# Sorted expert blocks in pairs, with the short half of the down product on alternating 64-row halves of TensorE

## The chip, the cores and the metric

One core of one Trainium2 chip runs the whole program. The time is that of one launch in device microseconds. TensorE appears in the profile as PE (matmul) and PEld (weight load); a "q" behind an engine's name is its sequencer, which reads registers, waits for semaphores and issues DMAs. DVE is VectorE, ACT ScalarE, POOL GpSimd, SP SyncE.

## The reference

A decoder layer over 2048 tokens of width 256 (32 sequences of 64): self-attention, cross-attention, and a mixture of experts, each followed by a residual sum and a layer norm. Only the mixture of experts matters here, all in float32:

```python
scores = softmax(x @ gate_w.T)                      # 16 experts
topk_w, topk_ids = top_k(scores, 6); topk_w /= topk_w.sum(-1)
for e in range(16):                                  # w13: 352x256, w2: 256x176 for each expert
    g, u = split(x @ w13[e].T)                       # 176 columns each
    out += combine[:, e] * ((silu(g) * u) @ w2[e].T) # the inner size of this product is 176 = 128 + 48
out += shared expert (inner size 352)
```

## The kernel before

The 2048 tokens are 16 tiles of 128. The first 11 tiles are routed sparsely: each row is scattered by GpSimd into `x_rows`, sorted by expert, each expert's part padded to blocks of 128 rows. This makes at most NS = 81 blocks, and each block belongs to one expert. The other 5 tiles go densely through every expert, partly before and partly after the sorted blocks.

The sorted blocks run between about 549 and 755 us. Block j passes through five engines. SP loads its 128 rows (`load_rows`, L535, three buffers `xg`). TensorE turns them (`turn_rows`, L1135, two transposes), and VectorE copies them to `xgT` (`expert_rows`, L1784). TensorE forms gate and up products, 352 columns, in two accumulating products of 128 rows (`expert_up`, L1141). ScalarE applies silu (`expert_silu`), VectorE multiplies (`expert_gate`, into `hid`, whose columns 176 to 255 are zeros). TensorE turns `hid` in two transposes (`expert_turn`, L1148), and ScalarE copies both halves to `hidT` (`expert_turned`, L1392). TensorE forms the down product, 256 columns, in two accumulating products (`expert_down`, L1154): the first over 128 rows of the inner size, the second also over 128 rows, of which 48 hold data. ScalarE copies the result to `yg` (`expert_out`) and stores it (`keep_rows`).

Which expert a block belongs to is known only at run time. `tables` computes, for every block, where its weights lie in `w13T` and `w2T`; the row `place` holds both lists. `place_of` (L1164) reads one entry into a register of TensorE's sequencer: an address step, a TENSOR_LOAD, a step for the bounds and an assertion, all on line L1166. The products then take their weights at this register's value, with an address step each (FUSED_REGOPS on L1144 and L1159).

The order on each engine is written out by hand. TensorE's (`sparse`, L1168) for block j is: read `place` for the down product of j-1 and for the up product of j+2; down product of j-1; turn `hid` of j; turn the rows of j+3; up product of j+2. The first six blocks are written out (p is j modulo 6), 72 run in a loop of 12 turns of six blocks (L1196), the last three are written out again. Buffers are in threes in SBUF and in twos in PSUM (`eG`, `eH`, `eY`); the two `eY` lie in different banks. A wait for a semaphore stands in the program just ahead of the product that needs it; for `expert_up` it is the one for `xgT` (s_gT), for `expert_down` the ones for `hidT` (s_ehT) and for a free `eY` (s_eyc).

Of the kernel before, what the change touches and what calls it, by code (L numbers as in the profile page):

```python
# [24 lines left out]
I32 = mybir.dt.int32  # L25
# [5 lines left out]
P = 128  # L31
# [42 lines left out]
def layer(nc, x, ctx, wq, wk, wv, wo, gamma, gate_w, w13, w2, sw13, sw2, out):  # L74
    stack = ExitStack()
    with stack:
        def sb(name, shape, dt=F32):
            return stack.enter_context(nc.sbuf_tensor(name, shape, dt))

        def sem(name):  # L80
            return stack.enter_context(nc.semaphore(name))
# [43 lines left out]
        veps3 = [sb(f"veps3{p}", [P, 1]) for p in range(2)]  # L125
        rstd3 = [sb(f"rstd3{p}", [P, 1]) for p in range(2)]
        share = sb("share", [P, T, TOPK])
        place = sb("place", [1, 2 * P], I32)

        second = ExitStack()  # L130

# [77 lines left out]
        owner = sb("owner", [P, E])  # L209
        expert = sb("expert", [P, 1])  # L210
        places = sb("places", [P, 2])

        xg = [sb(f"xg{p}", [P, D]) for p in range(3)]
        xgT = [sb(f"xgT{p}", [P, DC, P]) for p in range(3)]
# [110 lines left out]
        s_placed = sem("s_placed")  # L325
        s_sl = sem("s_sl")
        s_tab = sem("s_tab")
        s_tabp = sem("s_tabp")
        s_place = sem("s_place")
        s_scat = sem("s_scat")  # L330
# [60 lines left out]

        def chunks(w):
            return w.rearrange("(c p) n -> p c n", p=P)

        def row_of(ap, n):

# [65 lines left out]
        def _(sp):  # L462
# [72 lines left out]
            def load_rows(j, p):  # L535
                if not isinstance(j, int) or j >= 3:
                    sp.wait_ge(s_gTp, j - 2)
                n = j * P
                src = x_rows[n:n + P, :] if isinstance(j, int) else x_rows[bass.ds(n, P), :]
                sp.dma_start(xg[p][:, :], src).then_inc(s_xg[p], 16)  # L540

            sp.wait_ge(s_scat, 16 * TS * TOPK)
            for p in range(3):
                load_rows(p, p)
            with sp.Fori(1, NS // 3) as i:
                for p in range(3):
                    load_rows(3 * i + p, p)
            for j in range(NS // 3 * 3, NS):
                load_rows(j, j % 3)

            for n, t in enumerate(ORDER):
                sp.wait_ge(s_fin, n + 1)
# [164 lines left out]
        def _(pe):  # L717
# [423 lines left out]
            def expert_up(j, p, at):  # L1141
                pe.wait_ge(s_gT, j + 1)
                for c in range(DC):
                    mm = pe.matmul(eG[p % 2], xgT[p % 3][:, c, :], w13T[:, :, :, :].rearrange("p e c g -> p (e c g)")[:, bass.ds(at + c * G, G)],  # L1144
                                   start=(c == 0), stop=(c == DC - 1))
                mm.then_inc(s_eg, 1)

            def expert_turn(j, p):  # L1148
                pe.wait_ge(s_eh, j + 1)
                for k in range(2):  # L1150
                    mm = pe.transpose(eH[p % 2][:, k * P:(k + 1) * P], hid[p % 3][:, k * P:(k + 1) * P], ident[:, :])  # L1151
                mm.then_inc(s_ehTp, 1)

            def expert_down(j, p, at):  # L1154
                pe.wait_ge(s_ehT, j + 1)
                if not isinstance(j, int) or j >= 3:
                    pe.wait_ge(s_eyc, j - 2)
                for k in range(2):
                    mm = pe.matmul(eY[p % 2], hidT[p % 3][:, k, :],  # L1159
                                   w2T[:, :, :].rearrange("p e d -> p (e d)")[:, bass.ds(at + k * D, D)],  # L1160
                                   start=(k == 0), stop=(k == 1))
                mm.then_inc(s_ey, 1)

            def place_of(at, j, high):  # L1164
                ap = place[0:1, at + j:at + j + 1] if isinstance(j, int) else place[0:1, bass.ds(j + at, 1)]
                return pe.value_load(ap, min_val=0, max_val=high)  # L1166

            def sparse(j, p, i):  # L1168

                last = isinstance(j, int)  # L1170
                if not last or j >= 1:
                    down_at = place_of(P, j - 1, (E - 1) * 2 * D)
                if not last or j + 2 < NS:
                    up_at = place_of(0, j + 2, (E - 1) * DC * G)
                if not last or j >= 1:
                    expert_down(j - 1, (p - 1) % 6, down_at)
                expert_turn(j, p)
                if not last or j + 3 < NS:
                    turn_rows(j + 3, (p + 3) % 6, i + (p + 3) // 6)
                if not last or j + 2 < NS:  # L1180
                    expert_up(j + 2, (p + 2) % 6, up_at)

            pe.wait_ge(s_place, 1)
            turn_rows(0, 0, 0)
# [3 lines left out]
            down(UPS - 1)  # L1188
            turn_rows(2, 2, 0)
            expert_up(1, 1, place_of(0, 1, (E - 1) * DC * G))  # L1190
            for p in range(6):
                if p == 1:
                    pe.wait_ge(s_sh, EARLY)
                sparse(p, p, 0)
            rounds = (NS - 2) // 6
            with pe.Fori(1, rounds) as i:  # L1196
                for p in range(6):
                    sparse(6 * i + p, p, i)
            for j in range(6 * rounds, NS):
                sparse(j, j % 6, j // 6)  # L1200

            for q in range(UPS, UPS + TAIL):
                up(q, 0)
                if q > UPS:
                    turn_hid(q - 1)
                else:
                    expert_down(NS - 1, (NS - 1) % 6, place_of(P, NS - 1, (E - 1) * 2 * D))
                    pe.wait_ge(s_ehT, NS)
                if q == UPS + 1:
                    pe.wait_ge(s_eyc, NS)  # L1210
                up(q, 1)
                if q > UPS:
                    down(q - 1)
# [5 lines left out]
        def _(act):  # L1219
# [154 lines left out]
            for q in range(FIRST, UPS):  # L1374
                if q in (FIRST + 7, FIRST + 11, FIRST + 15):
                    prepare(EARLY + (q - FIRST - 7) // 4)
                if q == FIRST + 4:
                    score_exp(0, EARLY, 1)
                if q == FIRST + 18:
                    score_exp(EARLY, T, 2)  # L1380
                if q == FIRST + 17:
                    act.wait_ge(s_tabp, 1)
                    act.copy(place[:, :], b0[0:1, 0:2 * P]).then_inc(s_place, 1)
                gate_silu(q, 0)
                turned_hid(q - 1)
                gate_silu(q, 1)

            def expert_silu(j, p):
                act.wait_ge(s_eg, j + 1)
                act.activation(silu[p % 3][:, :], eG[p % 2][:, 0:I], ACT.Silu).then_inc(s_es, 1)  # L1390
# [11 lines left out]
            def keep_rows(j, p):  # L1402
                act.wait_ge(s_eyc, j + 1)
                n = j * P
                dst = y_rows[n:n + P, :] if isinstance(j, int) else y_rows[bass.ds(n, P), :]
                act.dma_start(dst, yg[p % 3][:, :]).then_inc(s_yst[p % 3], 16)

            def sparse(j, p, i):
                last = isinstance(j, int)
                if not last or j + 1 < NS:  # L1410
                    expert_silu(j + 1, (p + 1) % 6)
                if not last or j >= 1:
                    expert_out(j - 1, (p - 1) % 6, i + (p - 1) // 6)
                expert_turned(j, p)
                if not last or j >= 1:
                    keep_rows(j - 1, (p - 1) % 6)

            turned_hid(UPS - 1)
            expert_silu(0, 0)
            for p in range(6):  # L1420
                sparse(p, p, 0)
            rounds = (NS - 2) // 6
            with act.Fori(1, rounds) as i:
                for p in range(6):
                    sparse(6 * i + p, p, i)
            for j in range(6 * rounds, NS):
                sparse(j, j % 6, j // 6)

            for q in range(UPS, UPS + TAIL):
# [11 lines left out]
        def _(dve):  # L1441
# [234 lines left out]
            def tables():  # L1676
# [4 lines left out]
                dve.tensor_scalar(places[:, 0:1], expert[:, :], float(E - 1), float(DC * G), ALU.min, ALU.mult).then_inc(s_tab, 1)  # L1681
                dve.tensor_scalar(places[:, 1:2], expert[:, :], float(E - 1), float(2 * D), ALU.min, ALU.mult).then_inc(s_tab, 1)

            def gate(q, h):
                t, m, _, _ = task(q)
                n = 2 * q + h
                dve.wait_ge(s_si, n + 1)
                if h == 0:
                    if q == 0:
                        dve.wait_ge(s_pad, 5)  # L1690
                    if q >= 2:
                        dve.wait_ge(s_hTp, q - 1)
                for at, i, j in (((0, 0, I),), ((M1, 0, P), (R1, P, I)))[h]:
                    to, gated, others = dhid[q % 2][:, at:at + j - i], dsilu[n % 3][:, i:j], bUp[n % 3][:, I + i:I + j]
                    if m == MS - 1:
                        ins = dve.tensor_tensor(to, others, gated, ALU.mult)
                    else:
                        ins = dve.scalar_tensor_tensor(out=to, in0=others, scalar=comb[:, t - TS, 2 * m + h:2 * m + h + 1],  # L1698
                                                       in1=gated, op0=ALU.mult, op1=ALU.mult)
                ins.then_inc(s_hd, 1)  # L1700
# [169 lines left out]
```

## Time and profile before

| | us |
|---|---|
| median of 3 runs | 876.79 (876.5 to 883.12) |
| the profiled execution, its own time | 876.77 |
| its span, first to last instruction | 875.0 |
| sorted blocks, first to last down product | about 556 to 755 |

The profile is of one execution. Its span is 1.8 us shorter than its time, and the time agrees with the median.

### The profile page before, as it was taken

What the parts mean: (1) busy time and instruction counts of PE and PEld (TensorE: products, weight loads), DVE (VectorE), ACT (ScalarE), POOL (GpSimd) and SP (SyncE); (2) the same over time, 40 slices, a digit from 0 to 9 for tenths busy, and PEclk for the clock granted to TensorE, in tenths of its full rate; (3) what the DMA queues carried; (4) which work ended last, traced back from release to release, by engine and by line L of the source; (5) the groups of instructions that cost most, each with busy time, mean ns of one, the idle gap of its engine ahead of it and who ended that gap; (6) DMA issues with size and microseconds to landing.
All of it is one profiled execution on the core that took longest, in us unless ns stands there. A gap on an engine that the chain in (4) does not pass through costs nothing.

```text
span 875.0 us, 18394 instructions
## 1 busy us (share of the span) xinstructions
PE 830.1 (95%) x5206; PEld 535.9 (61%) x5207; DVE 496.1 (57%) x1254; ACT 379.2 (43%) x777; POOL 257.1 (29%) x486
## 2 busy tenths in 40 slices
PE   5999999989999999998999999999999999999995
PEld 3676777643333333334767777777777777777664
DVE  6666666668888888874865233333233332257663
ACT  2333333466777667775224233333333333322221
POOL 6243333321111111112237775000000000277771
PEclk9999999999999999999999999999999999999998
DMA  8666658842342423400002222233333333233331
GB/s 224 163 157 163 164 145 189 200 102 67 83 93 55 98 65 82 97 5 2 1 31 99 95 105 88 80 102 108 108 102 103 107 108 102 79 99 106 105 106 36
DMA packets 94483, 88.02 MB, mean 101 GB/s; under 512 B 12700, under 2 KB 83052, under 8 KB 94444
## 3 DMA queue, kind: packets, MB, share of 16 engines
q1 hardware_dynamic: 67104, 50.73, 23.8%
q10 hardware_dynamic: 21004, 19.47, 7.5%
q0 software_dynamic: 6336, 17.31, 6.2%
q8 instruction: 22, 0.36, 0.2%
q14 instruction: 17, 0.14, 0.1%
HBM read 51.04 MB, written 36.04 MB: 100 GB/s over the span
## 4 chain that ended last, share of the span: by engine, by line
PE 72%; ACT 6%; DVE 6%; issue 5%; POOL 5%; DMA 3%; SPq 1%; ACTq 0%; DVEq 0%; POOLq 0%
PE bank L1144 11%; PE bank L1067 11%; PE bank L1159 8%; PE bank L859 6%; PE bank L902 6%; ACT arena L1309 5%; POOL back L685 4%; PE bank L1084 4%; PE bank L890 3%; PE bank L733 2%; PE bank L782 2%; PE bank L1138 2%; PE bank L1151 2%; PE bank L1086 2%; PE bank L912 2%
## 5 line engine op out<-in xcount | busy, mean ns | idle before, releaser
L1522 DVE TENSOR_REDUCE nmax<-bank 128x2 f32<-128x512 f32 x256 | 164.8, 685 | 40.2 <-PE bank L859 38.5
L1067 PE MATMUL bank<-w13T,aT_all 128*128 128x352 f32 x448 | 154.9, 469 | 0.0
L685 POOL DMA_INDIRECT back<-y_rows,slot_i x66 | 66.9, 1014 | 221.8 <-DMA y_rows<-yg 203.0
L1309 ACT ACTIVATE arena<-bank 128x1024 f32<-128x1024 f32 x128 | 126.9, 1017 | 7.9 <-PE bank L890 7.6
L1144 PE MATMUL bank<-w13T,xgT 128*128 x324 | 109.5, 461 | 0.1
L1355 ACT ACTIVATE dsilu<-bank 128x176 f32<-128x176 f32 x112 | 35.5, 317 | 149.9 <-PE bank L1067 149.9
L1067 PEld LDWEIGHTS bank<-w13T,aT_all 128*128 128x128 f32 x448 | 80.9, 193 | 27.1 <-issue 1.6
L859 PE MATMUL bank<-ks,qs 128*128 128x512 bf16 x256 | 83.5, 388 | 2.7 <-DVE nmax L1522 2.5
L1159 PE MATMUL bank<-w2T,hidT 128*128 x324 | 83.4, 380 | 0.7 <-ACT hidT L1394 0.6
L902 PE MATMUL bank<-arena,vs 128*32 128x256 f32 x1024 | 78.7, 390 | 2.2 <-ACT arena L1309 0.8
L1790 DVE TENSOR_TENSOR hid<-bank,silu 128x176 f32<-128x176 f32 x81 | 27.7, 342 | 90.3 <-ACT silu L1390 90.3
L1698 DVE SCALAR_TENSOR_TENSOR dhid<-bank,comb,dsilu 128x176 f32<-128x176 f32 (+2 forms) x120 | 36.8, 334 | 69.9 <-ACT dsilu L1355 69.4
L1159 PEld LDWEIGHTS bank<-w2T,hidT 128*128 128x128 f32 x324 | 61.4, 190 | 22.3 <-issue 1.5
L674 POOL DMA_INDIRECT spare<-x_all,slot_i x66 | 64.4, 975 | 30.0 <-issue 19.1
L1144 PEld LDWEIGHTS bank<-w13T,xgT 128*128 128x128 f32 x324 | 55.3, 191 | 17.5 <-issue 0.3
L1786 DVE COPY xgT<-bank 128x256 f32<-128x256 f32 x81 | 34.3, 425 | 48.0 <-PE bank L1138 47.9
L1084 PE MATMUL bank<-w2T,dhidT 128*128 128x256 f32 x224 | 58.6, 385 | 1.6 <-ACT dhidT L1359 1.2
L1390 ACT ACTIVATE silu<-bank 128x176 f32<-128x176 f32 x81 | 25.7, 317 | 77.2 <-PE bank L1144 77.2
L611 POOL CAST nparts<-nmax 128x16 bf16<-128x16 f32 x32 | 6.3, 196 | 175.1 <-DVE nmax L1522 175.1
L859 PEld LDWEIGHTS bank<-ks,qs 128*128 128x128 bf16 x256 | 21.5, 96 | 52.0 <-DVE nmax L1522 29.8
L1084 PEld LDWEIGHTS bank<-w2T,dhidT 128*128 128x128 f32 x224 | 42.4, 193 | 16.9 <-ACT dhidT L1359 2.5
L890 PE MATMUL bank<-qs,ks 51*128 51x256 bf16 x512 | 46.6, 274 | 5.9 <-ACT arena L1309 3.5
(185 smaller groups left out, 1255.5 us busy)
## 6 DMA issues: line engine op xcount, KB each, us to landing
xg<-spare SPq DMA_DIRECT2D x81, 128.0 KB, 2.3
y_rows<-yg ACTq DMA_DIRECT2D x81, 128.0 KB, 2.4
spare<-w2T SPq DMA_DIRECT2D x64, 128.0 KB, 2.3
qs<-spare SPq DMA_DIRECT2D x32, 256.0 KB, 4.2
spare<-w2T SPq DMA_DIRECT2D x64, 96.0 KB, 3.7
ks<-spare SPq DMA_DIRECT2D x32, 192.0 KB, 3.3
aT_all<-in_L_ffn_w ACTq DMA_DIRECT2D x16, 352.0 KB
w2T<-in_ctx SPq DMA_DIRECT2D x32, 64.0 KB, 3.3
```

The lines of the kernel that those rows point to most:

```text
L674: pool.indirect_dma_start(out=x_rows[:, :], out_offset=bass.IndirectOffsetOnAxis(ap=slot_i[:, n:n + 1], axis=0), in_=x1_all[:, t, :], in_o ...
L685: pool.indirect_dma_start(out=back[t % 3][:, k, :], out_offset=None, in_=y_rows[:, :], in_offset=bass.IndirectOffsetOnAxis(ap=slot_i[:, n: ...
L859: pe.matmul(sS[c][:, :], qs[p][:, j, c * P:(c + 1) * P], ks[p][:, :, j, :], start=True, stop=True).then_inc(s_sc, 1)
L890: mm = pe.matmul(sT[k % 2][:, at:at + D], ks[p][rows, r, j, c * P:(c + 1) * P], qs[p][rows, j, :], start=True, stop=True)
L902: mm = pe.matmul(b0[32 * n:32 * n + 32, g * D:(g + 1) * D], vs[p][:, c, b * H + h, :], prob2[:, h // 2, h % 2, c, :], start=(c == 0), stop ...
L1067: mm = pe.matmul(bUp[n % 3], aT_all[:, t, c, :], w13T[:, 2 * m + h, c, :], start=(c == 0), stop=(c == DC - 1))
L1084: pe.matmul(bY, dhidT[:, h, :], w2T[:, 4 * m + 2 * h, :], start=(begin and h == 0), stop=False)
L1144: mm = pe.matmul(eG[p % 2], xgT[p % 3][:, c, :], w13T[:, :, :, :].rearrange("p e c g -> p (e c g)")[:, bass.ds(at + c * G, G)], start=(c = ...
L1159: mm = pe.matmul(eY[p % 2], hidT[p % 3][:, k, :], w2T[:, :, :].rearrange("p e d -> p (e d)")[:, bass.ds(at + k * D, D)], start=(k == 0), s ...
L1309: act.activation(prob2[:, k, :, :, :].rearrange("p h c q -> p (h c q)"), sT[k % 2][:, :], ACT.Exp, scale=SCALE).then_inc(s_ex, 1)
L1522: dve.tensor_reduce(nmax2[b][:, h % DC, :, h // DC], sS[h % DC][:, :].rearrange("p (r f) -> p r f", r=2), AX.X, ALU.max, negate=True).then ...
L1698: ins = dve.scalar_tensor_tensor(out=to, in0=others, scalar=comb[:, t - TS, 2 * m + h:2 * m + h + 1], in1=gated, op0=ALU.mult, op1=ALU.mult)
```

## The change

Blocks are taken in pairs on TensorE and ScalarE. For the pair j, j+1 TensorE's order becomes: read `place` for the down products of j-2 and j-1; the 128-row part of both; the 48-row part of j-2 on rows 0 to 47 and of j-1 on rows 64 to 111; read `place` for the up products of j+2 and j+3; turn `hid` of j; turn rows of j+3; up product of j+2; turn `hid` of j+1; turn rows of j+4; up product of j+3. So that the odd block's 48 rows of `hidT` come out on rows 64 to 111, its second transpose takes columns 64 to 191 of `hid` instead of 128 to 255. Its weights must lie on the same rows: SP reads `place` too and copies them, 48 rows of 1 KB, from `w2T` into one of three new buffers `w_rest`, for every odd block; TensorE waits for that copy (s_wr).

```diff
+            def load_rest(j, p):
+                if not isinstance(j, int) or j >= 6:
+                    sp.wait_ge(s_ey, j - 5)
+                at = sp.value_load(place_at(1, j), min_val=0, max_val=(E - 1) * 2 * D)
+                k = I - P
+                sp.dma_start(w_rest[p // 2][HALF:HALF + k, :],
+                             w2T[0:k].rearrange("p e d -> p (e d)")[:, bass.ds(at + D, D)]).then_inc(s_wr[p // 2], 16)
+            def step3(j, p):
+                load_rows(j, p % 3)
+                if p % 2 and (not isinstance(j, int) or j >= 2):
+                    load_rest(j - 2, (p - 2) % 6)
...
-                for k in range(2):
-                    mm = pe.transpose(eH[p % 2][:, k * P:(k + 1) * P], hid[p % 3][:, k * P:(k + 1) * P], ident[:, :])
+                for k, at in ((0, 0), (1, P - HALF * (p % 2))):
+                    mm = pe.transpose(eH[p % 2][:, k * P:(k + 1) * P], hid[p % 3][:, at:at + P], ident[:, :])
...
+            def down_main(j, p, at):
                 pe.wait_ge(s_ehT, j + 1)
-                if not isinstance(j, int) or j >= 3:
-                    pe.wait_ge(s_eyc, j - 2)
...
+                if not isinstance(j, int) or j >= 2:
+                    pe.wait_ge(s_eyc, j - 1)
+                pe.matmul(eY[p % 2], hidT[p % 3][:, 0, :], w2T_flat[:, bass.ds(at, D)], start=True, stop=False)
+            def down_rest_low(j, p, at):
+                k = I - P
+                pe.matmul(eY[p % 2], hidT[p % 3][0:k, 1, :], w2T_flat[0:k, bass.ds(at, D)], start=False,
+                          stop=True).then_inc(s_ey, 1)
+            def down_rest_high(j, p):
+                k = HALF + I - P
+                pe.matmul(eY[p % 2], hidT[p % 3][HALF:k, 1, :], w_rest[p // 2][HALF:k, :], start=False,
+                          stop=True).then_inc(s_ey, 1)
...
             def sparse(j, p, i):
...
+                    main0 = place_of(1, j - 2, (E - 1) * 2 * D)
+                    main1 = place_of(1, j - 1, (E - 1) * 2 * D)
+                    p0, p1 = (p - 2) % 6, (p - 1) % 6
+                    down_main(j - 2, p0, main0)
+                    down_main(j - 1, p1, main1)
+                    pe.wait_ge(s_wr[p1 // 2], 16 * (i + (p - 1) // 6 + 1))
+                    down_rest_low(j - 2, p0, main0 + D)
+                    down_rest_high(j - 1, p1)
...
+                    up0 = place_of(0, j + 2, (E - 1) * DC * G)
+                    up1 = place_of(0, j + 3, (E - 1) * DC * G)
                 expert_turn(j, p)
                     turn_rows(j + 3, (p + 3) % 6, i + (p + 3) // 6)
-                    expert_up(j + 2, (p + 2) % 6, up_at)
+                    expert_up(j + 2, (p + 2) % 6, up0)
+                    expert_turn(j + 1, p + 1)
+                    turn_rows(j + 4, (p + 4) % 6, i + (p + 4) // 6)
+                    expert_up(j + 3, (p + 3) % 6, up1)
...
             def sparse(j, p, i):          # ScalarE
+                    expert_out(j - 2, (p - 2) % 6, i + (p - 2) // 6)
                     expert_out(j - 1, (p - 1) % 6, i + (p - 1) // 6)
                 expert_turned(j, p)
+                    keep_rows(j - 2, (p - 2) % 6)
+                    expert_silu(j + 2, (p + 2) % 6)
+                    expert_turned(j + 1, p + 1)
                     keep_rows(j - 1, (p - 1) % 6)
+                    expert_silu(j + 3, (p + 3) % 6)
```

The loops of TensorE, ScalarE and SP still take six blocks a turn. VectorE's order is unchanged. The last block, number 80, has no partner and its 48 rows run alone.

## Rows read from the trace of the kernel before

**Rows 1.** The page, first part: busy us, share of the span, instructions.

```profile
PE 830.1 (95%) x5206; PEld 535.9 (61%) x5207; DVE 496.1 (57%) x1254; ACT 379.2 (43%) x777; POOL 257.1 (29%) x486
```

**Rows 2.** Busy time by engine, clock, DMA share and GB/s in the sorted stage.

```profile
555.90:755.00 199.10, 198.51 (x955) 152.58 (x956) 60.06 (x157) 77.18 (x241) 0.00 (x0) 1.00 0.34 102
```

**Rows 3.** Order of time, PE, two blocks: start, length, line, passes.

```profile
650.43 1.03 PE L1159 MATMUL bank<-w2T,hidT 128*128 x4
651.29 0.38 PE L1151 MATMUL bank<-ident,hid 128*128 128x128 f32 x2
651.51 0.38 PE L1138 MATMUL bank<-ident,xg 128*128 128x128 f32 x2
651.73 1.35 PE L1144 MATMUL bank<-w13T,xgT 128*128 x4
652.92 1.03 PE L1159 MATMUL bank<-w2T,hidT 128*128 x4
```

**Rows 4.** Order of time, 64-row products in the first stage (L771, L752).

```profile
59.69 1.14 PE L771 MATMUL bank<-w2T 64*128 64x256 f32 x8
60.66 1.03 PE L752 MATMUL bank<-w2T 64*128 64x256 f32 x8
61.62 0.52 PE L799 MATMUL bank<-ident,aT_all 88*128 88x88 f32 x4
```

**Rows 5.** Line L1166, all reads of `place`: ns min/median/max, first and last start.

```profile
L1166 PEldq TENSOR_LOAD <-place x162: 294/302/555, 548.7 to 751.8; - x162
```

**Rows 6.** The sequencer through one block, by line: L1144, L1166, L1157, L1159.

```profile
L1144 PEldq FUSED_REGOPS  x2: 42/44/46, 650.3 to 650.4; - x2
...
L1166 PEldq FUSED_REGOPS  x4: 42/98/151, 650.6 to 651.8; - x4
L1166 PEldq TENSOR_LOAD <-place x2: 297/298/298, 650.7 to 651.4; - x2
L1166 PEldq SEQ_ASSERT  x2: 18/18/18, 651.2 to 652.0; - x2
...
L1157 PEldq EVENT_SEMAPHORE  x2: 51/51/51, 649.7 to 652.1; - x2
...
L1159 PEldq FUSED_REGOPS  x2: 42/46/51, 652.2 to 652.3; - x2
```

**Rows 7.** The sequencer at the loop's end, line L1196.

```profile
L1196 PEldq FUSED_REGOPS  x12: 68/68/68, 565.8 to 730.3; - x12
...
L1196 PEldq COMPARE_BRANCH  x12: 76/208/208, 580.9 to 744.9; - x12
```

**Rows 8.** An early written-out block: reads of `place`, then weight loads and products.

```profile
L1166 PEldq TENSOR_LOAD <-place x2: 296/300/305, 554.5 to 555.1; - x2
...
555.86 0.73 PEld L1159 LDWEIGHTS bank<-w2T,hidT 128*128 128x128 f32 x4 [0.65 <-issue]
...
555.87 1.12 PE L1159 MATMUL bank<-w2T,hidT 128*128 x4
```

**Rows 9.** Order of time, one block, all engines: turned rows, their copy, ScalarE's work.

```profile
653.12 0.32 ACT L1390 ACTIVATE silu<-bank 128x176 f32<-128x176 f32 x1 [0.97 <-PE bank L1144]
653.47 0.34 DVE L1790 TENSOR_TENSOR hid<-bank,silu 128x176 f32<-128x176 f32 x1 [1.11 <-ACT silu L1390]
...
654.00 0.38 PE L1138 MATMUL bank<-ident,xg 128*128 128x128 f32 x2
654.06 0.37 ACT L1400 COPY yg<-bank 128x256 f32<-128x256 f32 x1 [0.63 <-PE bank L1159]
...
654.33 0.38 ACT L1394 COPY hidT<-bank 128x256 f32<-128x256 f32 x1
654.42 0.42 DVE L1786 COPY xgT<-bank 128x256 f32<-128x256 f32 x1 [0.61 <-PE bank L1138]
```

**Rows 10.** DMA issues: KB each, us to landing; and SP's issue of one.

```profile
xg<-spare SPq DMA_DIRECT2D x81, 128.0 KB, 2.3
...
w2T<-in_ctx SPq DMA_DIRECT2D x32, 64.0 KB, 3.3
...
L540 SPq DMA_DIRECT2D xg<-spare x6: 333/333/334, 642.1 to 654.6; - x6
```

More of the change, by code:

```diff
@@ L127, in layer @@
         share = sb("share", [P, T, TOPK])
-        place = sb("place", [1, 2 * P], I32)
+        place = sb("place", [1, 2, P], I32)
         second = ExitStack()
@@ L211, in layer @@
         places = sb("places", [P, 2])
+        w_rest = [sb(f"w_rest{p}", [P, D]) for p in range(3)]
         xg = [sb(f"xg{p}", [P, D]) for p in range(3)]
@@ L327, in layer @@
         s_tab = sem("s_tab")
+        s_wr = sems("s_wr", 3)
         s_tabp = sem("s_tabp")
@@ L393, in chunks, with place_at @@
             return w.rearrange("(c p) n -> p c n", p=P)
+        def place_at(k, j):
+            row = place[0:1, :, :].rearrange("o k n -> o (k n)")
+            return row[:, k * P + j:k * P + j + 1] if isinstance(j, int) else row[:, bass.ds(j + k * P, 1)]
         def row_of(ap, n):
@@ L540, in load_rows @@
                 sp.dma_start(xg[p][:, :], src).then_inc(s_xg[p], 16)
-            sp.wait_ge(s_scat, 16 * TS * TOPK)
[L543 to L549, printed above, removed]
+            def load_rest(j, p):
[9 more added lines that the diff above has]
+                    load_rest(j - 2, (p - 2) % 6)
+            sp.wait_ge(s_place, 1)
+            sp.wait_ge(s_scat, 16 * TS * TOPK)
+            for p in range(6):
+                step3(p, p)
+            with sp.Fori(1, NS // 6) as i:
+                for p in range(6):
+                    step3(6 * i + p, p)
+            for j in range(NS // 6 * 6, NS):
+                step3(j, j % 6)
+            load_rest(NS - 2, (NS - 2) % 6)
             for n, t in enumerate(ORDER):
@@ L1149, in expert_turn @@
                 pe.wait_ge(s_eh, j + 1)
-                for k in range(2):
-                    mm = pe.transpose(eH[p % 2][:, k * P:(k + 1) * P], hid[p % 3][:, k * P:(k + 1) * P], ident[:, :])
+                for k, at in ((0, 0), (1, P - HALF * (p % 2))):
+                    mm = pe.transpose(eH[p % 2][:, k * P:(k + 1) * P], hid[p % 3][:, at:at + P], ident[:, :])
                 mm.then_inc(s_ehTp, 1)
-            def expert_down(j, p, at):
+            w2T_flat = w2T[:, :, :].rearrange("p e d -> p (e d)")
@@ L1155, in expert_down @@
+            def down_main(j, p, at):
                 pe.wait_ge(s_ehT, j + 1)
-                if not isinstance(j, int) or j >= 3:
-                    pe.wait_ge(s_eyc, j - 2)
[L1158 to L1166, printed above, removed]
+                if not isinstance(j, int) or j >= 2:
+                    pe.wait_ge(s_eyc, j - 1)
+                pe.matmul(eY[p % 2], hidT[p % 3][:, 0, :], w2T_flat[:, bass.ds(at, D)], start=True, stop=False)
@@ new lines, in down_rest_low, with place_of @@
+            def down_rest_low(j, p, at):
[6 more added lines that the diff above has]
+                          stop=True).then_inc(s_ey, 1)
+            def place_of(k, j, high):
+                return pe.value_load(place_at(k, j), min_val=0, max_val=high)
@@ L1168, in sparse @@
             def sparse(j, p, i):
                 last = isinstance(j, int)
-                if not last or j >= 1:
-                    down_at = place_of(P, j - 1, (E - 1) * 2 * D)
+                if not last or j >= 2:
+                    main0 = place_of(1, j - 2, (E - 1) * 2 * D)
[6 more added lines that the diff above has]
+                    down_rest_high(j - 1, p1)
@@ L1173, in sparse @@
                 if not last or j + 2 < NS:
-                    up_at = place_of(0, j + 2, (E - 1) * DC * G)
-                if not last or j >= 1:
-                    expert_down(j - 1, (p - 1) % 6, down_at)
+                    up0 = place_of(0, j + 2, (E - 1) * DC * G)
+                if not last or j + 3 < NS:
+                    up1 = place_of(0, j + 3, (E - 1) * DC * G)
                 expert_turn(j, p)
@@ L1180, in sparse @@
                 if not last or j + 2 < NS:
-                    expert_up(j + 2, (p + 2) % 6, up_at)
+                    expert_up(j + 2, (p + 2) % 6, up0)
+                if not last or j + 1 < NS:
+                    expert_turn(j + 1, p + 1)
+                if not last or j + 4 < NS:
+                    turn_rows(j + 4, (p + 4) % 6, i + (p + 4) // 6)
+                if not last or j + 3 < NS:
+                    expert_up(j + 3, (p + 3) % 6, up1)
             pe.wait_ge(s_place, 1)
@@ L1190, in _ @@
             expert_up(1, 1, place_of(0, 1, (E - 1) * DC * G))
-            for p in range(6):
-                if p == 1:
+            for p in range(0, 6, 2):
+                if p == 2:
                     pe.wait_ge(s_sh, EARLY)
                 sparse(p, p, 0)
-            rounds = (NS - 2) // 6
+            rounds = (NS - 3) // 6
             with pe.Fori(1, rounds) as i:
-                for p in range(6):
+                for p in range(0, 6, 2):
                     sparse(6 * i + p, p, i)
-            for j in range(6 * rounds, NS):
+            for j in range(6 * rounds, NS, 2):
                 sparse(j, j % 6, j // 6)
@@ L1206, in _ @@
                 else:
-                    expert_down(NS - 1, (NS - 1) % 6, place_of(P, NS - 1, (E - 1) * 2 * D))
+                    main0 = place_of(1, NS - 1, (E - 1) * 2 * D)
+                    down_main(NS - 1, (NS - 1) % 6, main0)
+                    down_rest_low(NS - 1, (NS - 1) % 6, main0 + D)
                     pe.wait_ge(s_ehT, NS)
@@ L1382, in _ @@
                     act.wait_ge(s_tabp, 1)
-                    act.copy(place[:, :], b0[0:1, 0:2 * P]).then_inc(s_place, 1)
+                    act.copy(place[:, :, :].rearrange("o k n -> o (k n)"), b0[0:1, 0:2 * P]).then_inc(s_place, 1)
                 gate_silu(q, 0)
@@ L1409, in sparse @@
                 last = isinstance(j, int)
-                if not last or j + 1 < NS:
-                    expert_silu(j + 1, (p + 1) % 6)
-                if not last or j >= 1:
+                if not last or j >= 2:
+                    expert_out(j - 2, (p - 2) % 6, i + (p - 2) // 6)
                     expert_out(j - 1, (p - 1) % 6, i + (p - 1) // 6)
                 expert_turned(j, p)
-                if not last or j >= 1:
+                if not last or j >= 2:
+                    keep_rows(j - 2, (p - 2) % 6)
+                if not last or j + 2 < NS:
+                    expert_silu(j + 2, (p + 2) % 6)
+                if not last or j + 1 < NS:
+                    expert_turned(j + 1, p + 1)
+                if not last or j >= 2:
                     keep_rows(j - 1, (p - 1) % 6)
+                if not last or j + 3 < NS:
+                    expert_silu(j + 3, (p + 3) % 6)
             turned_hid(UPS - 1)
             expert_silu(0, 0)
-            for p in range(6):
+            expert_silu(1, 1)
+            for p in range(0, 6, 2):
                 sparse(p, p, 0)
-            rounds = (NS - 2) // 6
+            rounds = (NS - 3) // 6
             with act.Fori(1, rounds) as i:
-                for p in range(6):
+                for p in range(0, 6, 2):
                     sparse(6 * i + p, p, i)
-            for j in range(6 * rounds, NS):
+            for j in range(6 * rounds, NS, 2):
                 sparse(j, j % 6, j // 6)
```

## The prediction

> **What bounds the kernel now.** I read the page first: PE is busy 830 of 875 us, every other engine under 62% [rows 1]. Then the stage that the change touches, from the first to the last of its down products: PE 198.5 of 199.1 us, at the full granted clock, VectorE 60, ScalarE 77, DMA a third [rows 2]. So TensorE alone sets this stage. The order of time shows how: a block takes 652.92 - 650.43 = 2.49 us, and its pieces adjoin. Down product 0.86, turn of `hid` 0.22, turn of rows 0.22, up product 1.19 [rows 3]. The down product is four passes (two for each float32 product), so 0.86 / 4 = 0.216 a pass, whether 128 or 48 rows hold data. A pair now costs 4.97 us.
>
> A second thing must be read, because no busy column counts it: TensorE's sequencer. It reads `place` twice a block, and while it does, it hands over no later product. A TENSOR_LOAD takes 302 ns in the median [rows 5]. With its address step, bounds step and assertion it is 0.75 us: the two assertions of a block start at 651.2 and 652.0, and the durations add to 46 + 300 + 151 + 18 = 515 ns, so some 60 ns lie between any two [rows 6]. From the moment the sequencer passes the wait for `xgT` of one block (650.3) to the address step of the next down product (652.2) it takes 1.9 us, 1.5 of them for the two reads [rows 6]. TensorE does not notice today, since at 650.3 it still has up to the end of the up product at 652.92 to do, 2.6 us [rows 3]. Where this lead is missing it does notice: in the first written-out blocks the reads start at 554.5 and 555.1, the down product's weights are loaded only at 555.86, and the weight loads sat idle for 0.65 us, put down to "issue" [rows 8].
>
> **The change, part by part. (1) TensorE's own work.** Of a pair's eight down passes, four become two steps of two if the halves run together. In the first stage the kernel already issues 64-row float32 products on alternating halves: eight passes on L771 begin at 59.69, eight on L752 at 60.66, the next full-height product at 61.62 [rows 4]. One after the other, eight would take 1.73 us; they take 0.97 and 0.96. Four steps are 0.864, so the way in costs 0.10 and the way out 0.10. A pair's last parts then take 2 x 0.216 + 0.20 = 0.63 in place of 0.86, and its whole work 4.97 - 0.23 = 4.74 us. Bounds: 4.54 if the 0.20 is hidden, 5.17 if nothing overlaps; I take 4.74, whose row is the same kind of product. The Trainium skill ("TensorEngine Tiling (Array Packing)", Key Properties) says that changing the tiling mode drains TensorE, which speaks against a change that goes in and out once per pair. The trace agrees, with 0.20 us for both; without that rule this part would be worth 0.43 a pair.
>
> **(2) TensorE's sequencer.** The number of reads stays at four a pair, but they move. Two stand ahead of the four down parts, two between these parts and the turn of `hid` of j. Behind the second two wait turn, rows j+3, and everything later. While they are read, TensorE has only what was handed over before: the two main parts and the two rests, 0.86 + 0.63 = 1.49 us. The sequencer needs from the address step of the first main part: the second part's waits and address (0.2, as the steps from 652.1 to 652.3 [rows 6]), the new wait for s_wr and the low part's address (0.2, the same steps), the step behind it (0.1), two reads (1.5) [rows 6]: 2.0 us. Its lead at the main parts is too small to cover the rest, so the turn is late by some 0.5 us less that lead.
>
> Late turns cost only if they come round again, and they do. The rows j+3 are turned right behind that turn, VectorE copies them to `xgT`, and the sequencer waits for this copy before the up product of j+3, the last thing ahead of the next pair's reads. The circle, in us:
> - wait for `xgT` passed to the address of the first main part: 1.9 [rows 6]
> - to the end of the second reads: 2.0, as above
> - handing over to the first pass: 0.15 (0.10 for weights that were not loaded ahead: four passes of the late down product took 1.12, usually 1.03 [rows 3, 8]; the other 0.05, from the address step, is an estimate)
> - turn of `hid` 0.22 [rows 3]; turn of rows to the end of the copy: 654.00 to 654.84, 0.84 [rows 9]
> - the sequencer sees it: 0.04, an estimate below one of its steps [rows 6]
>
> The sum is 5.15. Once in three pairs the loop's end adds its branch and two steps, 0.31 [rows 7] (one step's length is taken like the others) plus gaps, less a step that is replaced: 0.38, so 0.13 a pair. This makes 5.28 us against 4.97 now: TensorE waits for its sequencer, and part 1 is lost in that wait. Bounds: 5.1 if the new waits cost half, 5.7 if each first read of two takes near its maximum of 0.555 [rows 5]. I take 5.28, as both reads of the block shown took 297 to 298 ns [rows 6] and the median over all 162 is 302 [rows 5].
>
> **(3) The written-out blocks.** Their reads lack the address step, 555.1 - 554.5 = 0.6 [rows 8], so the circle is about 4.7, even with part 1. Three pairs ahead of the loop and two behind it gain at most 0.2 each; I count -0.6 for all.
>
> **(4) The copy of weights.** SP gets, once a pair, a wait for a down product that is over five blocks old, a read of 0.75 (as on TensorE, no row of SP has one) and a DMA of 48 KB to issue (0.33) [rows 10]; behind it waits the next `load_rows`. Two row loads and this make under 2.5 us of SP in 5. The copy lands in 2.3 to 3.3 us (128 KB of rows, 64 KB of context [rows 10]), and is issued two pairs, some 10 us, before its use. Cost nothing, covered by these 10 us; if they were gone, TensorE would stand for up to 3.3 + 0.75 + 0.33 = 4.4 a pair. DMA is at 0.34 [rows 2]; 48 KB on top of the 512 KB a pair moves now add a tenth of it.
>
> **(5) ScalarE and VectorE.** The same 2 x (0.32 + 0.37 + 0.38) and 2 x (0.34 + 0.42) us a pair [rows 9], far below 5. The two copies to `yg` now follow each other, so `hidT` of j is ready about 0.4 later; the main part of j needs it half a pair later. Nothing.
>
> **Sum.** The loop has 72 blocks, 36 pairs: 36 x 0.31 = +11.2; the written-out pairs -0.6; together +10.6 on the profiled execution's 876.8, which is also the median: 887 us.
>
> **The rivals.** *TensorE bound, the change does what it is for:* 4.74 a pair, 40 x -0.23 = -9, 867.6 us. For it speak the tiled rows of the first stage and that the reads' number is unchanged. It needs the circle under 4.74: four reads at 0.61 in place of 0.75, or a lead that I overlook. *The same with way in and out hidden:* 4.54, 40 x -0.43 = -17, 859.6; only if the circle is also under 4.54. The same page's table (Theoretical Speedup) names 2x for a short dimension of up to 64 rows; the 16 passes of the first stage reached 3.46 / 1.93 = 1.8. *Nearly even:* the circle comes out at 4.75 to 5.05, because the new waits merge with address steps: 869 to 880. *Heavier:* reads at the upper bound, 5.7 a pair, 36 x 0.73 = +26, 903. *The halves do not run together* (5.17): under the circle of 5.28 this changes nothing, so it is no case of its own.
>
> **How the numbers follow.** Forecast (circle of 5.1 to 5.5, 881 to 896) 0.55; nearly even 0.18; TensorE bound 0.13; hidden 0.07; heavier 0.07. The range 866 to 899 leaves out the hidden case and most of the heavier one, 0.12 together. About 1%, 868.0 to 885.6, is what a measurement of this kernel can tell from no change. Slower: 0.41 of the forecast's 0.55 and the heavier case, 0.48. Faster: the hidden case and half of the TensorE-bound one that lies on the edge, rounded up to 0.15. Same: the rest, 0.37.
>
> **What would show it.** In the stage PE falls from 99.7% to about 91% busy, with one idle stretch of about 0.4 us per pair ahead of the turn of `hid` of j, ended by "issue"; the first passes there are longer by 0.1. The period of a pair is 5.3 us, and the sequencer stands still at the wait for `xgT`. The rests show two passes within some ns of each other. If instead PE stays gapless at 4.7, the sequencer's steps between the products cost less than I take them for. If PE idles at the rests on s_wr, the copy is late and part 4 is wrong.

## The result, and the profile after

The changed kernel takes 892.55 us, the median of four runs (888.07 to 894.52), against 877.49 us before (four runs, 876.5 to 883.12): a ratio of 1.0164, with an interval from 1.0127 to 1.0201. It is slower by some 15 us, clear of the spread. The profiled execution took 888.07 us, with a span of 886.3, 11.3 more than before.

The page's first part has the same busy time for TensorE as before and a longer span [rows 1]. The window over the sorted stage (columns as in rows 2) shows where the rest lies:

```profile
PE 830.1 (94%) x5206; PEld 509.4 (57%) x5207; DVE 491.3 (55%) x1254; ACT 377.5 (43%) x777; POOL 257.6 (29%) x486
```

```profile
556.40:765.00 208.60, 197.01 (x939) 125.32 (x939) 56.16 (x153) 73.90 (x236) 0.00 (x0) 1.00 0.34 104
```

PE is busy 197.0 of 208.6 us, where it was gapless [rows 2], at the same full clock. The period of a pair in the loop, from one turn of `hid` of the even block to the next, is 5.35 us in the mean of 36 pairs (the loop takes three pairs a round; in the median they take 5.20, 5.07 and 5.84, with the loop's end in the third); before it was 4.97. So the loop took 192.7 us in place of 179.0, +13.7. The written-out pairs gained 0.15 ahead of the loop and 0.56 behind it. The stages ahead, which the change leaves as they are, were 1.8 shorter in this execution. Together that is the span's +11.3, within 0.1.

The order of time on PE through one pair of the changed kernel (start, length, line, passes), to be held against rows 3:

```profile
640.38 1.03 PE L1181 MATMUL bank<-w2T,hidT 128*128 x4
641.34 0.48 PE L1185 MATMUL bank<-w2T,hidT 48*128 x1
641.35 0.48 PE L1190 MATMUL bank<-w_rest,hidT 48*128 48x256 f32 x1
641.66 0.38 PE L1185 MATMUL bank<-w2T,hidT 48*128 x1
641.66 0.38 PE L1190 MATMUL bank<-w_rest,hidT 48*128 48x256 f32 x1
642.16 0.43 PE L1172 MATMUL bank<-ident,hid 128*128 128x128 f32 x2
642.43 0.38 PE L1159 MATMUL bank<-ident,xg 128*128 128x128 f32 x2
642.65 1.35 PE L1165 MATMUL bank<-w13T,xgT 128*128 x4
...
644.27 1.35 PE L1165 MATMUL bank<-w13T,xgT 128*128 x4
645.75 0.91 PE L1181 MATMUL bank<-w2T,hidT 128*128 x3
```

The halves do what they are meant to: the low part (L1185) and the high part (L1190) start within 10 ns, and the next two 0.32 later. But two joints are open. The turn (L1172) comes 0.50 after the last step, 0.20 more than in the kernel with shorter reads (below). The next main part (645.75) comes 1.48 after the start of the up product, where 1.19 is the rule [rows 3], 0.29 late. Over the 36 pairs the turn is late by 0.335 in the mean and the main part by 0.094. The two are not alike. The turn is late in all three pairs of a round, by 0.55 in the first, 0.31 in the second and 0.18 in the third (medians). The main part is late only in the first, right behind the loop's end, by 0.30, and the pair that begins at 645.75 is such a one. In the other two it is on time, as here, 1.18 after the start of the up product:

```profile
650.11 1.35 PE L1165 MATMUL bank<-w13T,xgT 128*128 x4
651.29 1.03 PE L1181 MATMUL bank<-w2T,hidT 128*128 x4
```

What the turn waits for stands in the sequencer's rows of that pair (lines, ns min/median/max, first to last start):

```profile
L1194 PEldq FUSED_REGOPS  x4: 37/101/151, 640.7 to 641.9; - x4
L1194 PEldq TENSOR_LOAD <-place x2: 299/304/310, 640.8 to 641.5; - x2
L1194 PEldq SEQ_ASSERT  x2: 18/18/18, 641.3 to 642.1; - x2
```

and in the order of time of PEld and VectorE beside them (the bracket gives the idle time ahead and what ended it):

```profile
642.15 0.20 PEld L1172 LDWEIGHTS bank<-ident,hid 128*128 128x128 f32 x2 [0.51 <-issue]
...
642.85 0.42 DVE L1839 COPY xgT<-bank 128x256 f32<-128x256 f32 x1 [1.57 <-PE bank L1159]
```

The second pair of reads starts at 640.7, once the rests are handed over, and its last assertion runs at 642.1; the turn's weights are loaded at 642.15. TensorE's last product started at 641.66. The rows turned next reach `xgT` at 642.85 + 0.42 = 643.27, and the sequencer takes its address steps for the up product behind that wait at 643.3. It has stood there for 0.86 us (0.75 in the mean of the 36 pairs). Then come the loop's branch, the next pair's reads and, late, its main part:

```profile
L1238 PEldq COMPARE_BRANCH  x1: 207/207/207, 643.7 to 643.7; - x1
...
L1194 PEldq TENSOR_LOAD <-place x2: 300/300/300, 644.1 to 644.8; - x2
```

Over the stage the chain repeats, as the view of waits of 556.4 to 765 shows (us in total, times, longest):

```profile
PEld bank L1172 <- issue: 31.6, 79, 0.9
PEld bank L1181 <- issue: 15.8, 38, 0.7
PEld bank L1185 <- issue: 13.3, 40, 0.3
PE bank L1172 <- issue: 8.6, 24, 0.5
```

No engine is listed as waiting for `w_rest`. Its copy (columns as in rows 10):

```profile
w_rest<-w2T SPq DMA_DIRECT2D x40, 48.0 KB, 1.9
```

### The profile page after: what moved, and what is told of

Read it like the earlier page. It is cut to its first block, busy times and chain, and to the rows that moved or that the text cites. A ratio compares the mean times of both kernels' runs of the same rounds, so it can differ in the third digit from the quotient of the medians.

```text
span 886.3 us, 18573 instructions
## 1 busy us (share of the span) xinstructions
PE 830.1 (94%) x5206; PEld 509.4 (57%) x5207; DVE 491.3 (55%) x1254; ACT 377.5 (43%) x777; POOL 257.6 (29%) x486
## 4 chain that ended last, share of the span: by engine, by line
PE 72%; issue 6%; ACT 6%; POOL 5%; DVE 5%; DMA 4%; SPq 1%; ACTq 0%; POOLq 0%; DVEq 0%
PE bank L1165 11%; PE bank L1088 10%; PE bank L923 6%; PE bank L880 6%; ACT arena L1353 5%; PE bank L1181 4%; PE bank L1105 4%; POOL back L706 4%; PE bank L911 3%; PE bank L754 3%; PE bank L1172 3%; PE bank L1185 3%; PE bank L803 2%; PE bank L1159 2%; PE bank L1107 2%
## 5 line engine op out<-in xcount | busy, mean ns | idle before, releaser
L1088 PE MATMUL bank<-w13T,aT_all 128*128 128x352 f32 x448 | 151.4, 460 | 0.0
L1444 ACT COPY yg<-bank 128x256 f32<-128x256 f32 x81 | 26.3, 375 | 54.9 <-PE bank L1190 54.2
L923 PEld LDWEIGHTS bank<-arena,vs 128*32 128x32 f32 x1024 | 21.2, 108 | 41.6 <-issue 27.3
```

The lines of the kernel that those rows point to most:

```text
L923: mm = pe.matmul(b0[32 * n:32 * n + 32, g * D:(g + 1) * D], vs[p][:, c, b * H + h, :], prob2[:, h // 2, h % 2, c, :], start=(c == 0), stop ...
L1088: mm = pe.matmul(bUp[n % 3], aT_all[:, t, c, :], w13T[:, 2 * m + h, c, :], start=(c == 0), stop=(c == DC - 1))
```

## The experiments

The theory: the order of the reads on TensorE's sequencer makes a circle (reads, turn, rows turned, copy, wait, reads) that is longer than TensorE's work, and it costs all of the loss. The rivals: the switching between full-height and half-height products costs it, or the copy of weights and its wait do. All but one ran in three rounds or more, `four_ahead` in one. Ratios are to the kernel before in the same session (its median 876.19 and 878.1 us).

**The changed kernel again**, with no edit, for the spread.

> The changed kernel once more, for a second profile. Every theory: 888 to 895 us. If the sequencer's circle of waits sets the sorted blocks, a pair in the loop takes 5.37 us as in the first profile, and TensorE's sequencer stands some 0.8 us per pair at the wait for xgT.

890.34 us (888.63 to 894.86), 1.0161 [1.0097, 1.0225]; a pair 5.346. The loss repeats, and the sequencer stands 0.75 us a pair at the wait for `xgT`, near the 0.8 expected.

**One read of the second two moved behind the turn.**

```
-                if not last or j + 3 < NS:
-                    up1 = place_of(0, j + 3, (E - 1) * DC * G)
                 expert_turn(j, p)
...
                 if not last or j + 3 < NS:
+                    up1 = place_of(0, j + 3, (E - 1) * DC * G)
                     expert_up(j + 3, (p + 3) % 6, up1)
```

> The changed kernel with one line moved: the read of place for the up product of j+3 stands just ahead of that product, behind the turned rows of j+4, where the sequencer waits for xgT anyway. Theory of the sequencer's circle: the read's 0.75 us leaves the circle (5.37 - 0.75 = 4.62, under TensorE's own 4.74; with the loop's end about 4.8 to 4.9 a pair), so 36 x 0.5 = 18 us less than the changed kernel: 870 to 876 us. Rival, changing the tiling mode is what costs: no change, 888 to 895. Rival, the weights' copy is late: no change, 888 to 895.

882.0 us (877.89 to 887.88), 1.0053 [1.0016, 1.0091]; a pair 5.13. The gain is 8 us, less than half of the 18 expected. The turn is in time again in all 36 pairs (0.306 after the last product, as in the kernel with shorter reads below), but the first main part is now late by 0.146 in the mean. PE and VectorE of one pair of this kernel in order of time:

```profile
660.90 1.12 PE L1181 MATMUL bank<-w2T,hidT 128*128 x4
...
662.59 0.44 PE L1172 MATMUL bank<-ident,hid 128*128 128x128 f32 x2
662.87 0.38 PE L1159 MATMUL bank<-ident,xg 128*128 128x128 f32 x2
```

```profile
663.29 0.42 DVE L1838 COPY xgT<-bank 128x256 f32<-128x256 f32 x1 [1.78 <-PE bank L1159]
```

and the sequencer's reads that follow:

```profile
L1194 PEldq FUSED_REGOPS  x4: 46/101/151, 664.0 to 665.5; - x4
L1194 PEldq TENSOR_LOAD <-place x2: 300/432/563, 664.1 to 665.2; - x2
L1194 PEldq SEQ_ASSERT  x2: 18/18/18, 664.9 to 665.7; - x2
```

The next main part starts at 666.01. The circle has a second form: TensorE's own down parts 1.69 (660.90 to 662.59), turn 0.28, rows to the end of the copy 0.84 (662.87 to 663.71), to the reads 0.3, the reads 1.7 (one of them took 563 ns), to the product 0.3: 5.11. I had only taken 0.75 off the first form and forgotten that the products themselves come into the circle when the sequencer no longer leads them. The pair shown also has a long read. Such reads recur at the same two places in all 12 rounds of the loop: the first read of the second pair takes 0.54 to 0.72 us, that of the third 0.44 to 0.64. At the usual 0.30 the sum would be 4.85, just under TensorE's own 4.891 (below). By this sum the loss that is left stands with the long reads and, ahead of the first pair, with the loop's end; no run parts the two.

**The same reads, shorter.** The bounds step and the assertion of each read are left out; nothing moves.

```
-                return pe.value_load(place_at(k, j), min_val=0, max_val=high)
+                return nc.values_load(place_at(k, j), engines=[mybir.EngineType.PE], min_val=0, max_val=high,
+                                      skip_runtime_bounds_check_because="tables() caps the expert at E - 1")
```

> The changed kernel, whose reads of place on TensorE leave out the bounds step and the assertion (0.15 + 0.02 us and two gaps, 0.28 of 0.75 us); the same values are read. Theory of the sequencer's circle: 5.37 - 4 x 0.28 = 4.25, so TensorE's own work sets the pair, 4.74 us: 892 - 36 x 0.63 = about 868 us (865 to 872), idle of PE in the stage under 1%. Rivals, tiling mode or late copy: 888 to 895, as no product and no wait for data is touched.

873.99 us (869.89 to 877.29), 0.9957 [0.9925, 0.9988]; a pair 4.891, and no idle time in the loop. Some 0.29 us off each of four reads (0.151 + 0.018 and two gaps of 0.06 [rows 6]), with halves, switching and copy all in place, takes the whole loss away and a little more. It is 2 us above the range expected, since TensorE's own work is 4.891 a pair and not the 4.74 taken. This is the version that beats both kernels, the one before by 0.4%. PE in order of time, then the stage's window:

```profile
651.03 1.03 PE L1181 MATMUL bank<-w2T,hidT 128*128 x4
651.99 0.48 PE L1185 MATMUL bank<-w2T,hidT 48*128 x1
652.00 0.48 PE L1190 MATMUL bank<-w_rest,hidT 48*128 48x256 f32 x1
652.31 0.38 PE L1185 MATMUL bank<-w2T,hidT 48*128 x1
652.32 0.38 PE L1190 MATMUL bank<-w_rest,hidT 48*128 48x256 f32 x1
652.62 0.44 PE L1172 MATMUL bank<-ident,hid 128*128 128x128 f32 x2
652.90 0.38 PE L1159 MATMUL bank<-ident,xg 128*128 128x128 f32 x2
...
655.92 0.81 PE L1181 MATMUL bank<-w2T,hidT 128*128 x3
```

```profile
557.00:749.00 192.00, 191.90 (x941) 128.22 (x939) 57.20 (x156) 71.71 (x235) 0.00 (x0) 1.00 0.37 114
```

Here the joints can be read with nothing waiting. From the last main pass to the first step it takes 0.309 in place of 0.216, from step to step 0.319, from the last step (its low part) to the turn 0.312, and the turn's own two passes lie 0.056 further apart: 0.093 + 0.103 + 0.096 + 0.056, about 0.35 for one excursion to half height (means of 36 pairs). Two passes fewer save 2 x 0.216 = 0.43. The net is 0.08: 4.972 - 4.891. The stage's waits (columns as above) part the two things:

```profile
PEld bank L1172 <- issue: 19.0, 78, 0.3
PEld bank L1185 <- issue: 13.3, 40, 0.3
PEld bank L1181 <- issue: 0.5, 1, 0.5
```

The 13.3 us at L1185 and 19.0 of the 31.6 at L1172 are there with and without the late turns: idle time of the weight loads that belongs to the switch and to the rhythm of the products. The 12.6 us more at L1172 and the 15.3 more at L1181 are the sequencer's.

**The same shortening in the kernel before**, so that it is not the shorter read itself that gains.

> The control: the kernel before, with its reads of place shortened in the same way. Theory of the sequencer's circle: no gain, since TensorE never waited for these reads there, 2.486 us a block as before, 876 to 878 us (the first written-out blocks may gain up to 1 us). If shorter reads help whatever the order, it would gain as much as the changed kernel does from them.

878.03 us (873.27 to 880.23), 0.9999 [0.9974, 1.0025]; a pair 4.972. Where the sequencer has a lead, a shorter read is worth nothing.

**The changed order alone**: pairs and reads as in the change, but both rests at full height, with no copy and no wait for it.

```
-                if p % 2 and (not isinstance(j, int) or j >= 2):
-                    load_rest(j - 2, (p - 2) % 6)
...
-                for k, at in ((0, 0), (1, P - HALF * (p % 2))):
+                for k, at in ((0, 0), (1, P)):
...
-                pe.matmul(eY[p % 2], hidT[p % 3][0:k, 1, :], w2T_flat[0:k, bass.ds(at, D)], start=False,
+                pe.matmul(eY[p % 2], hidT[p % 3][:, 1, :], w2T_flat[:, bass.ds(at, D)], start=False,
...
-                    pe.wait_ge(s_wr[p1 // 2], 16 * (i + (p - 1) // 6 + 1))
                     down_rest_low(j - 2, p0, main0 + D)
-                    down_rest_high(j - 1, p1)
+                    down_rest_low(j - 1, p1, main1 + D)
```

> The changed kernel with its order in pairs, but without the halves: both last parts are full-height products of 128 rows as in the kernel before, no copy of weights, no wait for it. TensorE's own work is 4.97 us a pair again. Theory of the sequencer's circle: the circle loses the wait for the copy and gains an address step, 5.35 to 5.45 a pair, so 36 x 0.4 = 15 us above the kernel before, 888 to 895: the order of the reads alone costs what the change cost. Rival, going in and out of the half-height mode costs it: 875 to 879, as the kernel before.

893.12 us (887.51 to 895.5), 1.016 [1.0111, 1.021]; a pair 5.374. With neither halves nor switching nor copy, the kernel is as slow as the changed one. One pair, PE in order of time:

```profile
653.74 1.03 PE L1182 MATMUL bank<-w2T,hidT 128*128 x4
654.90 0.43 PE L1169 MATMUL bank<-ident,hid 128*128 128x128 f32 x2
```

The turn comes 1.16 after the first of four passes that take 0.86 [rows 3]: 0.30 late here, 0.22 in the mean; the next main part is late by 0.095 in the mean, again behind the loop's end. Both rivals fall here.

**The changed order alone, reads shorter.** Both edits together.

> The same with the shortened reads. Theory: the circle falls to about 4.3, TensorE's work of 4.972 sets the pair, 874 to 879 us, as the kernel before; against the changed kernel with shortened reads (4.891 a pair) it is 36 x 0.08 = 3 us slower, which is all that the halves are worth.

877.23 us (872.22 to 882.19), 0.9994 [0.996, 1.0027]; a pair 4.972, the period before. ScalarE's new order is in this run too, so it is not what costs. The same joint:

```profile
651.28 1.03 PE L1182 MATMUL bank<-w2T,hidT 128*128 x4
652.14 0.38 PE L1169 MATMUL bank<-ident,hid 128*128 128x128 f32 x2
```

**Both rests on the low half, one after the other, reads shorter**, with no copy: the switch is paid and nothing overlaps.

```
...
-                for k, at in ((0, 0), (1, P - HALF * (p % 2))):
+                for k, at in ((0, 0), (1, P)):
...
-                return pe.value_load(place_at(k, j), min_val=0, max_val=high)
+                return nc.values_load(place_at(k, j), engines=[mybir.EngineType.PE], min_val=0, max_val=high,
+                                      skip_runtime_bounds_check_because="tables() caps the expert at E - 1")
...
-                    pe.wait_ge(s_wr[p1 // 2], 16 * (i + (p - 1) // 6 + 1))
                     down_rest_low(j - 2, p0, main0 + D)
-                    down_rest_high(j - 1, p1)
+                    down_rest_low(j - 1, p1, main1 + D)
```

> The changed kernel with shortened reads, where both last parts run on rows 0 to 47, one after the other, without the copy of weights. If going in and out of half height costs 0.35 us a pair, as the profile with shortened reads suggests (0.78 us for two steps that stream 0.43), a pair takes 4.97 + 0.35 = 5.32: about 888 us. If the 0.35 comes only with two halves at once, 4.97 a pair: 874 to 879.

889.95 us (886.74 to 892.72), 1.0133 [1.0088, 1.0178]; a pair 5.316. That is 0.344 over the full-height form of the same order, with PE busy throughout: the price of the excursion by itself.

```profile
651.09 1.13 PE L1182 MATMUL bank<-w2T,hidT 48*128 x4
652.15 0.44 PE L1169 MATMUL bank<-ident,hid 128*128 128x128 f32 x2
```

**All four reads ahead of the down parts**, nothing else changed.

```
+                if not last or j + 2 < NS:
+                    up0 = place_of(0, j + 2, (E - 1) * DC * G)
+                if not last or j + 3 < NS:
+                    up1 = place_of(0, j + 3, (E - 1) * DC * G)
                 if not last or j >= 2:
                     main0 = place_of(1, j - 2, (E - 1) * 2 * D)
...
-                if not last or j + 2 < NS:
-                    up0 = place_of(0, j + 2, (E - 1) * DC * G)
-                if not last or j + 3 < NS:
-                    up1 = place_of(0, j + 3, (E - 1) * DC * G)
                 expert_turn(j, p)
```

> The changed kernel with the same instructions, but all four reads of a pair ahead of the down parts. Theory of the sequencer's circle: from the wait for xgT to the first main part it is 1.9 + 1.5 = 3.4 us, then TensorE's down parts, turn, rows and the copy, 0.86 + 0.78 + 0.22 + 0.84 and 0.2 to hand over, with the loop's end 6.4 us a pair, 36 x 1.05 = 38 us above the changed kernel: about 930. If only the number of reads counted (the sequencer's total), or the halves' mode, it would stay at 888 to 895.

940.46 us (939.36 to 941.57), 1.0721 [1.0669, 1.0774]; a pair 6.637, with 50 us of idle time in the loop, nearly all ahead of the first main part:

```profile
648.98 1.35 PE L1165 MATMUL bank<-w13T,xgT 128*128 x4
652.00 1.12 PE L1181 MATMUL bank<-w2T,hidT 128*128 x4 [1.67 <-issue]
```

The same reads, the same products: 1.28 us a pair from their place in the order alone. Expected were about 930 us and 6.4 a pair: the loop grew by 46 us and not 38, with reads of mostly 0.5 to 0.6 us at two places of a round, and the written-out pairs ahead of the loop, which the sum left out, add 3.4.

## Why the prediction was right, and where it missed

*The forecast* was 887 us, slower, and the kernel is slower, at 892.55, by the mechanism named: late turns that come round again. That it is this one is shown by three runs together: the order alone is as slow (1.016), shorter reads in it undo the loss (0.9994), and shorter reads without it do nothing (0.9999).

*(2) The circle.* Worked out 5.28 us a pair, measured 5.35, so 36 x 0.07 = 2.5 us of the rest. One mis-sized term is here, the loop's end. Without it the sum was 5.15, and the two periods without it, 5.20 and 5.07, have a mean of 5.14. The third is 0.70 longer, where I took 0.38. From the address step of the last up product to the next read of `place` it takes 0.76 with the branch (643.31 to 644.07) and 0.35 without (649.15 to 649.50), about the 0.38; the remaining 0.3 comes behind it, in more address steps and one read of 0.42 to 0.44 us. The other steps can be set beside the rows: from the sequencer's address step of the first main part (640.2) to the last assertion of the second reads (642.1) some 1.9 to 2.0, as taken; turn weights 0.05 later; the turn 0.27 apart from the rows, since its weights were not loaded ahead, in place of 0.22. The period of the changed order hardly depends on the products: 5.353 with 4.89 of work, 5.374 with 4.97. The order of waits sets it. With one read moved the same sum failed: I took the circle to shrink by 0.75, and 5.13 came, as TensorE's own down parts then stand in it.

*(1) TensorE's own work* is mis-sized as well: 4.74 predicted, 4.891 measured with nothing waiting, within the bounds (4.54 to 5.17). I took 0.20 for way in and out from the first stage [rows 4]; it is 0.35. The first stage has all of it, and I read two terms of four. Its steps one by one, from the kernel before:

```profile
59.39 0.37 PE L765 MATMUL bank<-nrow,ones 3*128 3x512 bf16 x1
59.69 0.49 PE L771 MATMUL bank<-w2T 64*128 64x256 f32 x2
...
60.01 0.38 PE L771 MATMUL bank<-w2T 64*128 64x256 f32 x2
...
61.31 0.38 PE L752 MATMUL bank<-w2T 64*128 64x256 f32 x2
...
61.75 0.39 PE L799 MATMUL bank<-ident,aT_all 88*128 88x88 f32 x3
```

The 0.97 from which I took the way in starts with the first half-height step, so its 0.10 is the joint from the first step to the second, 0.32 (59.69 to 60.01). The way in itself stands ahead of it: 0.30 (59.39 to 59.69), where the two passes of L765 lie 0.23 apart. The way out is 0.31 (61.31 to 61.62), as I read it, and the next product's first two passes are 0.13 apart (61.62 to 61.75), the later ones 0.08. In the changed kernel this size is buried in the circle; in the version with short reads it is 40 x 0.15 = 6 us of the 6.4 between the 867.6 us of the rival "TensorE bound" and the 873.99 measured. The Trainium skill ("TensorEngine Tiling (Array Packing)", Key Properties) says that a change of tiling mode drains TensorE; the traces agree, in that the joints into and out of half height are longer, 0.35 us for one round trip. They also agree with its rule that tiles work independently (the two halves start some 7 ns apart).

*(3) The written-out pairs*: -0.6 predicted, -0.7 measured.

*(4) The copy of weights*: nobody waits for it, as predicted; it landed in 1.9 us, below my 2.3 to 3.3. Its issue is dearer than the 0.33 taken, 0.55 us on SP, which costs nothing there. *(5) ScalarE and VectorE*: busy 74 and 56 us of the stage's 209, no bound.

*What would show it.* I named one idle stretch of about 0.4 a pair, ahead of the turn. The rows show the turn late by 0.335 in the mean, and a second joint that I had not named: behind the loop's end the main part is late as well, by 0.30, which is 0.094 in the mean. The two passes of the turn take 0.43 in place of 0.38 [rows 3], longer by 0.05 and not 0.1. PE's share of the stage is 197.0 / 208.6 = 94%, not 91%. A pass is recorded as busy beyond the moment at which the next may start (0.38 us for the last rest, with the turn 0.31 behind it when nothing waits), so the first part of each lateness does not show as idle. The wait for `xgT`, the two rests within some ns of each other and the release "issue" came as named.

*The sum*: +10.6 predicted, +11.3 in the profiled execution, +15.1 between the medians. The loop and the written-out pairs give 13.7 - 0.7 = +13.0, within the interval of the ratio (877.49 x 0.0127 to 0.0201 is +11.1 to +17.6). The profiled execution reached the first turn of `hid` of the sorted stage at 552.04, the one of before at 553.85, with the same code ahead of it. The traces have a difference there. Ahead of the sorted stage the granted clock stood at 0.5, the lower level (1.2 GHz), for 13.7 us in the execution of before and for 6.8 us in that of the changed kernel. TensorE had paused just ahead of each such stretch, for 1.0 to 2.5 us. In the four runs of the changed kernel too the time goes with the mean granted clock: 888.07 us at 0.993, 891.87 at 0.988, 893.22 at 0.987, 894.52 at 0.985. So the profiled execution was the fastest of the four by what happened outside the loop, and its nearness to the forecast is in part luck; that the clock is all of it is not shown.

Also open: why the reads at some places of the loop take up to 0.72 us where the median is 0.30; and whether rests of four blocks taken together, one excursion for two pairs, would make the halves pay. That was not tried.

## What to carry to other kernels

A step that the sequencer does (reading a value, an address, an assertion) is free only while the engine still has more work in hand than the step takes. Before regrouping products, list for each read what was handed over ahead of it, and follow the late product round to the next read: a late turn that feeds the wait ahead of the following reads costs in every round. And weigh an excursion to half height by its whole round trip, the next full-height product included, against the passes that it saves.

## What the runs showed of the hardware that was not expected

One excursion to half-height float32 products and back costs 0.35 us, whether the two parts overlap (4.891 = 4.972 - 0.43 + 0.35) or not (5.316 = 4.972 + 0.344). So two 48-row products in a row on one half are dearer than the same two at full height by just that price.

The Trainium skill ("DMA: Bandwidth & Descriptors", Latency and other measured facts) names some 600 ns as the floor of a `tensor_load`. The reads of `place`, a row in SBUF, took 294 to 302 ns in the least and the median [rows 5], below that floor; the measurement decides. With the steps and gaps around it a whole read is 0.75 us of the sequencer's time.
